# Attention turns of a transformer block: the indirect row stores in slots of their own, the parts of the maxima ahead of the last mask, the key rotation first, and the first parts of keys and queries one slot later

## The chip, the core and the metric

One core of one Trainium2 chip runs the whole program. The metric is the device time of one execution in microseconds. Five kinds of engine work side by side, each through its own list of instructions in order: TensorE (PE, with its weight loads PEld) multiplies matrices, VectorE (DVE), ScalarE (ACT) and GpSimd (POOL) work on tiles, and SyncE (SP) issues most DMA transfers. They meet only at semaphores: an instruction that has to wait holds up everything behind it on its own engine.

## The reference, cut to what matters

The block has two halves, each behind a modulated layer norm. The change lies in the second half, in its attention. B is 32 batches of 256 tokens with 128 features.

```
h = _layernorm(x) * (1 + cb) + sb
x = x + gb * _L0_ffn_ref(h, ...)

def _L0_ffn_ref(x, ...):
    x = x + mla_attention(rmsnorm(x, norm1_w), ...)
    x = x + moe(rmsnorm(x, norm2_w), ...)

def mla_attention(x, ...):
    q = heads(x @ Wq.T)                          # 16 heads of 8
    latent = layernorm(x @ Wdkv.T, ln_g, ln_b)   # 64 wide
    k, v = heads(latent @ Wuk.T), heads(latent @ Wuv.T)
    q, k = apply_rope(q), apply_rope(k)
    scores = where(causal, q @ k.T / sqrt(8), -inf)
    return merge(softmax(scores) @ v) @ Wo.T

def moe(x, ...):       # 4 experts, the one with the largest logit per token
```

## The kernel before, in words

The program has four stages: the linear attention of the first half (to about 480 us), the attention turns of the second half (about 480 to 1150 us), the expert stage on rows sorted by expert, and the output. Only the second is touched.

**Turns and slots.** A batch passes through eight turns; in turn `i` the engines work on batch i+4 (`NORM`), i+3 (`PROJ`: projections, query rotation), i+2 (`STACK`: the parts of the keys, and the loads of both stacks), i+1 (`MAXI`: row maxima), i (`PROB`: exponentials, first half), i-1 (`LATE`: second half), i-2 (`TAIL`: output projection, residual, router logits) and i-3 (`ROUTE`: each token's row in the sorted array, and the store to it). `turns(...)` unrolls 10 turns at the start and the rest at the end; the 21 between are a loop whose pass holds 3 turns. Each engine has its own `body(i, on_)`, which goes through eight slots j = 0 to 7, and within a slot through its steps in the order in which they are written. That order, written out by hand, is the schedule; nothing is reordered.

**Score precision.** Queries and keys are split into three bf16 parts that add up to the f32 value. GpSimd adds the two halves of a rotation into `rt` (`rotated`, L1058). ScalarE writes part 0 as the bf16 copy of `rt` (`part(…, a=0, …)`, L1150), VectorE forms the remainder `rr` (`rest_of`, L1302), ScalarE writes part 1 from it, and VectorE writes part 2 as `rr` minus part 1 (`last_part`, L1349). `x` is 0 for queries, 1 for keys. SyncE stores every part to `parts_dram` (`part_store`, L936) and loads the stacks `qs` and `ks` from there in the batch's `STACK` turn (L969, L970, L972). `max_mm` in the next turn is the first to need them.

**Maxima.** TensorE writes 12 groups of scores with the mask added (`scores_for_max`, L1570 to L1582), VectorE takes their negated maxima (`maximum`, L1278). GpSimd splits them into three bf16 parts (`largest_in_parts`, L1045 to L1051), TensorE transposes these (L1637), ScalarE copies them into `nT` (L1184), SyncE stores `nT` to `negmax_dram` (L951) and loads it back as three rows of `qs` (L959). The second set of score matmuls (`scores_for_exp`, L1534 and L1538) then gives scores minus maximum. Its first group waits for that load, `negmax_in`; it stands at the head of slot 4 of TensorE. ScalarE takes the exponentials (L1138), two groups in even slots and one in odd ones, GpSimd zeroes the upper triangle of the diagonal blocks (`keys_after_queries`, L1036, once a slot), and TensorE multiplies with the values (`values`, L1557, in odd slots).

**SyncE's order in a turn**, which decides when the transfers go:

```
part_store(i + STACK, 1, 0)
sp.dma_start(... negmax_dram <- nT ...)            # L951
part_store(i + STACK, 1, 1)
part_store(i + STACK, 1, 2)
sp.dma_start(qs[...] <- negmax_dram ...)           # L959
sp.dma_start(...)                                  # L969, L970, L972: the stacks
part_store(i + PROJ, 0, a)   for a in range(3)
```

`part_store(s, x, a)` begins with a wait for `p0_ready`, `p1_ready` or `parts_ready` of that part.

**Rows.** VectorE's `place_rows` (slot 1, L1329 to L1342) writes `row_at`; GpSimd writes the token's number beside the row (L1090, slot 6) and stores the two tiles of 128 rows with one indirect DMA each (L1105, slot 6). These are issued by GpSimd itself.

**Other steps of VectorE that the prediction names**: `xn` (L1367) and the statistics of the latent `la_st` (L1262), `rotate` (L1295, the product with cosine and sine, from PSUM), `choose` (L1307 to L1321, the router's five small instructions), `normalised` (L1286, L1289, which gives `on`).

Of the kernel before, what the change touches and what calls it, by code (L numbers as in the profile page):

```python
# [19 lines left out]
TB = T // P  # L20
# [697 lines left out]
def feed_forward(nc, out, x_res, ident, mhalf, rowmod_dram, constants):  # L718
# [21 lines left out]
    with ExitStack() as ctx:  # L740
# [275 lines left out]
        def _(pool):  # L1016
# [43 lines left out]
            def body(i, on_):  # L1060
                for j in range(SLOTS):
                    lag, p = probability_step(j)
                    if j == 0 and on_(STACK):
                        rotated(i + STACK, 1)
                    if on_(lag):
                        keys_after_queries(i + lag, p // 2, p % 2)
                    if j == 1 and on_(NORM):
                        s = i + NORM
                        rstd(s, ln_mv[:, :, 1], ln_ve, ln_rs, EPS, 1.0, "f_mean", "f_eps", "f_rstd", "f_xn")
                    if j == 2 and on_(NORM):  # L1070
                        s = i + NORM
                        pool.wait_ge(mod_in, 16 * (s.n + 1))
                        wait(pool, "f_xn", s)
                        pool.tensor_tensor(xc[:, :, :], xn[:, :, :], mod_bc[:, 1:2, :].broadcast_to([P, TB, D]), ALU.mult)\
                            .then_inc(S["f_scaled"], 1)
                        wait(pool, "f_scaled", s)
                        pool.tensor_tensor(r_res[:, bass.ts(s.n, TB), :], xc[:, :, :],
                                           mod_bc[:, 0:1, :].broadcast_to([P, TB, D]), ALU.add).then_inc(S["h_ready2"], 1)
                    if j == 3 and on_(PROJ):
                        s = i + PROJ  # L1080
                        rstd(s, la_mv[:, :, 1], la_ve, la_rs, EPS, 1.0, "la_mean", "la_eps", "la_rstd", "la_ready")
                    if j == 4 and on_(TAIL):
                        s = i + TAIL
                        rstd(s, s2[:, :], s2e, s2r, EPS_RMS, 1.0 / D, "t_sq", "t_eps", "t_rstd", "a2_ready")
                    if j == 6 and on_(TAIL):
                        s = i + TAIL
                        if not isinstance(s.n, int) or s.n > 2:
                            pool.wait_ge(rows_out, 16 * TB * (s.n + -2))
                        apart(pool)
                        pool.tensor_tensor(a2[s.par][:, :, D], token[:, bass.ts(s.n, TB)], keep1[:, 0:TB], ALU.mult).then_inc(S["number_ready"], 1)  # L1090
                    if j == 4 and on_(PROJ):
                        rotated(i + PROJ, 0)
                    if j == 5 and on_(NORM):
                        s = i + NORM
                        rstd(s, s1[:, :], s1e, s1r, EPS_RMS, 1.0 / D, "f_sq", "f_eps2", "f_rstd2", "a1_ready")
                    if j == 7 and on_(MAXI):
                        largest_in_parts(i + MAXI)
                    if j == 6 and on_(ROUTE):

                        s = i + ROUTE  # L1100
                        wait(pool, "row_at_ready", s)
                        wait(pool, "number_ready", s)
                        apart(pool)
                        for t in range(TB):
                            pool.indirect_dma_start(rows_dram[:, :], bass.IndirectOffsetOnAxis(row_at[:, t:t + 1], 0),  # L1105
                                                    a2[s.par][:, t, :], None).then_inc(rows_out, 16)
            turns(pool, body, *BATCH_TURNS)
# [18 lines left out]
        def _(act):  # L1126
# [38 lines left out]
            def body(i, on_):  # L1165
                for j in range(SLOTS):
                    lag, p = probability_step(j)
                    if on_(lag):
                        for g in ((3 * (p // 2), 3 * (p // 2) + 1) if p % 2 == 0 else (3 * (p // 2) + 2,)):
                            exponentials(i + lag, g)  # L1170
                    if j == 0 and on_(PROJ):
                        s = i + PROJ
                        copied(s, "a1Tp", ("q_mm", s + -1), a1T[:, :], PS[:, MB, 0:T], "a1T_ready")
                    if j == 0 and on_(TAIL):
                        s = i + TAIL
                        copied(s, "onTp", ("wo_mm", s + -1), onT[:, :], PS[:, MB, T:2 * T], "onT_ready")
                    if j == 0 and on_(STACK):
                        part(i + STACK, 1, 0, rt, "rt_ready", "p0_ready")
                    if j == 1 and on_(PROB):
                        s = i + PROB  # L1180
                        wait(act, "nTp", s)
                        if not isinstance(s.n, int) or s.n > 0:
                            act.wait_ge(negmax_out, 16 * s.n)
                        act.activation(nT[:, :], PS[0:3 * MH, MB, T:T + T // 2].bitcast(BF16), ACT.Copy)\  # L1184
                           .then_inc(S["nT_ready"], 1)
                    if j == 1 and on_(STACK):
                        part(i + STACK, 1, 1, rr, "rr1_ready", "p1_ready")
                    if j == 2 and on_(LATE):
                        values_out(i + LATE, 0)
                    if j == 3 and on_(TAIL):  # L1190
                        squares(i + TAIL, "r_ready", "t_eps", sqk, s2, "t_sq")
                    if j == 4 and on_(NORM):
                        squares(i + NORM, "h_ready2", "f_eps2", sqj, s1, "f_sq")
                    if j == 4 and on_(PROJ):
                        part(i + PROJ, 0, 0, rt, "rt_ready", "p0_ready")
                    if j == 5 and on_(PROJ):
                        s = i + PROJ
                        wait(act, "laTp", s)
                        wait(act, "v_mm", s + -3)
                        act.activation(laT[s.par][0:LAT, :], PS[0:LAT, RB, 0:T], ACT.Identity, scale=lng[:, 0:1],  # L1200
                                       bias=lnb[:, 0:1]).then_inc(S["laT_ready"], 1)
                        part(s, 0, 1, rr, "rr1_ready", "p1_ready")
                    if j == 6 and on_(TAIL):
                        s = i + TAIL
                        copied(s, "a2Tp", ("lg_mm", s + -1), a2T[:, :], PS[:, MB, T:2 * T], "a2T_ready")
                    if j == 6 and on_(LATE):
                        values_out(i + LATE, 1)
                    if j == 7 and on_(NORM):
                        s = i + NORM
                        wait(act, "f_rstd2", s)  # L1210
                        wait(act, "a1Tp", s + -1)
                        apart(act)
                        for t in range(TB):
                            act.activation(a1[:, t, :], r_res[:, bass.ts(s.n, TB), :][:, t, :],
                                           ACT.Copy, scale=s1r[:, t:t + 1]).then_inc(S["a1_ready"], 1)
                    if j == 5 and on_(PROB):
                        s = i + PROB
                        wait(act, "v_mm", s)
                        wait(act, "pv_done", s + -2)
                        heads = PS[:, WB, 0:T].rearrange("p (t r e c d) -> p (t r) e c d", t=TB, r=2, e=2, c=4)  # L1220
                        for e in range(2):
                            act.activation(v1[s.par][:, :, :, e, :, 16 * e:16 * e + MD].rearrange("p t r c d -> p (t r) c d"),
                                           heads[:, :, e], ACT.Copy).then_inc(S["v_ready"], 1)
# [23 lines left out]
        def _(dve):  # L1247
# [104 lines left out]
            def body(i, on_):  # L1352
                for j in range(SLOTS):
                    lat = PS[:, MB, 0:TB * LAT].rearrange("p (t c) -> p t c", t=TB)
                    if j == 1 and on_(STACK):
                        rest_of(i + STACK, 1)
                    if j == 2 and on_(STACK):
                        last_part(i + STACK, 1)
                    if j == 1 and on_(NORM):
                        s = i + NORM  # L1360
# [33 lines left out]
                        place_rows(i + ROUTE)  # L1394
                    if j == 3 and on_(PROJ):
                        rotate(i + PROJ, 0, "q_mm")
                    if j == 5 and on_(PROJ):
                        rest_of(i + PROJ, 0)
                    if j == 6 and on_(PROJ):
                        last_part(i + PROJ, 0)  # L1400
                    if j == 7 and on_(TAIL):
                        choose(i + TAIL)
                    if j == 7 and on_(PROJ):
                        rotate(i + PROJ, 1, "k_mm")
                    if j == 7 and on_(LATE):
                        normalised(i + LATE)
                    for g in MAXIMA[j][1:] if on_(MAXI) else ():
# [391 lines left out]
```

## Time and profile before

| | us |
|---|---|
| median of 3 runs | 1374.25 |
| lowest and highest run | 1372.28, 1376.09 |
| the profiled execution's own time | 1373.22 |
| its span in the profile | 1371.0 |
| mean granted clock of TensorE | 0.937 |
| busy: PE, DVE, ACT, POOL | 1076.1, 969.5, 642.8, 658.1 |
| attention turns in the loop | about 600 to 1022 |

The span is the time from the first to the last instruction in the profile; the 2.2 us between it and the execution's time lie around it. The other views: the waits name an instruction and what released it; the chain of waits is followed back from the last instruction, so that its pieces are the work and the transfers that set the end; a timeline lists merged instructions with, in brackets, how long the engine was idle before them and what ended that. "issue" is time in which the engine waited for nothing that the profile shows.

### The profile page before, as it was taken

The numbers are of one execution on the slowest core, as the hardware profiler recorded it, in microseconds if no ns is written. First come the engines' busy times: TensorE is split into PE (matmuls) and PEld (weight loads), VectorE is DVE, ScalarE is ACT, GpSimd is POOL, SyncE is SP. The second block draws the span as 40 slices with busy tenths as digits, with TensorE's granted clock in tenths as the row PEclk, the third lists the DMA queues.
The fourth block names the chain that finished last, engine by engine and source line by source line (L and its number), as shares of the span: only waits on it lengthen the run. The fifth ranks groups of instructions, "written<-read, shape, count | busy, mean of one in ns | idle before, by whom it ended". The sixth has DMA issues, their size and how long they took to land.

```text
span 1371.0 us, 34018 instructions
## 1 busy us (share of the span) xinstructions
PE 1076.1 (78%) x9664; PEld 770.8 (56%) x9664; DVE 969.5 (71%) x2464; ACT 642.8 (47%) x1553; POOL 658.1 (48%) x1056
## 2 busy tenths in 40 slices
PE   3778888888875378888888888888888873999950
PEld 1456455454644246565566656666566552999950
DVE  2858788777874478887887877887887733555547
ACT  2433444545341236566565656656556551444420
POOL 0522222122222547677677777777676553344420
PEclk9889999999997589999999999999999995999985
DMA  7100000000000354434434434434443401221138
GB/s 215 37 5 5 8 4 8 4 8 4 4 8 4 74 113 105 94 90 101 93 91 95 102 85 92 104 89 92 99 96 87 82 11 30 56 57 54 57 89 245
DMA packets 112770, 92.43 MB, mean 67 GB/s; under 512 B 12739, under 2 KB 104547, under 8 KB 109318
## 3 DMA queue, kind: packets, MB, share of 16 engines
q1 hardware_dynamic: 108358, 82.75, 25.6%
q0 software_dynamic: 4352, 8.96, 2.0%
q8 instruction: 28, 0.46, 0.1%
q14 instruction: 32, 0.26, 0.1%
HBM read 51.44 MB, written 39.44 MB: 66 GB/s over the span
## 4 chain that ended last, share of the span: by engine, by line
PE 18%; issue 14%; POOL 12%; DVE 8%; DMA 7%; ACT 6%; SPq 1%; POOLq 1%; ACTq 1%; DVEq 0%
PE PS L1745 5%; PE PS L1732 5%; ACT pexp L1138 4%; DMA qs<-negmax_dram 3%; POOL rt L1058 3%; POOL rows_dram L1105 2%; POOL pexp L1036 2%; PE PS L1742 1%; DVE nm L1278 1%; ACT parts L1150 1%; PE PS L1534 1%; DMA rt<-rowmod_dram 1%; DMA o_sb<-y_dram 1%; PE PS L1557 1%; PE PS L1521 1%
## 5 line engine op out<-in xcount | busy, mean ns | idle before, releaser
L1278 DVE TENSOR_REDUCE nm<-PS 128x2 f32<-128x512 f32 (+1 forms) x384 | 255.6, 684 | 76.5 <-PE PS L1574 43.4
L1138 ACT ACTIVATE pexp<-PS 128x512 f32<-128x512 f32 x384 | 214.0, 592 | 115.5 <-PE PS L1534 71.6
L1036 POOL TENSOR_SCALAR_AFFINE_SELECT pexp<-pexp 128x512 f32<-128x512 f32 x256 | 164.0, 641 | 111.3 <-ACT pexp L1138 110.4
L1121 POOL DMA_INDIRECT y_dram<-rt,to x68 | 66.7, 980 | 103.4 <-ACT rt L1237 80.5
L1557 PE MATMUL PS<-pexp,v 128*32 128x256 f32 (+1 forms) x2048 | 110.4, 333 | 1.3 <-ACT o_sb L1144 0.9
L1582 PE MATMUL PS<-ks,qs 128*128 128x256 bf16 x512 | 99.4, 277 | 0.0
L1534 PE MATMUL PS<-qs,ks 128*128 128x256 bf16 x512 | 83.0, 278 | 12.3 <-DMA qs<-negmax_dram 11.0
L1577 PE MATMUL PS<-above_sb,ident_b 128*128 128x256 bf16 x256 | 71.7, 280 | 23.8 <-DVE nm L1278 20.7
L221 POOL TENSOR_SCALAR ln_ve<-ln_mv 128x4 f32<-128x4 f32 x16 | 3.7, 230 | 168.5 <-DVE ln_mv L367 168.5
L564 PE MATMUL PS<-qg_bd,kg 128*128 128x512 f32 x128 | 59.1, 604 | 26.9 <-DVE sg L429 25.1
L1557 PEld LDWEIGHTS PS<-pexp,v 128*32 128x32 f32 x2048 | 53.8, 109 | 45.3 <-issue 19.2
L1745 PE MATMUL PS<-pexp 128*128 128x128 f32 x544 | 76.7, 285 | 0.0
L1105 POOL DMA_INDIRECT rows_dram<-a,row_at x64 | 65.0, 1015 | 23.1 <-issue 19.8
L1732 PE MATMUL PS<-o_sb,pexp 128*128 128x128 f32 x544 | 75.2, 281 | 0.0
L237 POOL TENSOR_TENSOR x_res<-x_res,yg 128x512 f32 (+1 forms) x16 | 20.3, 1266 | 108.8 <-DVE yg L403 108.8
L1150 ACT ACTIVATE parts<-rt 128x256 bf16<-128x256 f32 x64 | 26.7, 416 | 97.6 <-POOL rt L1058 97.5
L1242 ACT ACTIVATE pexp<-PS 128x512 f32<-128x512 f32 x68 | 40.6, 597 | 59.6 <-PE PS L1745 45.3
L550 PE MATMUL PS<-wvg,hT 128*128 128x512 f32 x128 | 60.8, 619 | 9.7 <-DVE og L472 9.7
L1475 DVE COPY pexp<-w 128x512 f32 x68 | 32.7, 481 | 49.8 <-PE PS L1745 34.2
L1745 PEld LDWEIGHTS PS<-pexp 128*128 128x128 f32 x544 | 67.3, 195 | 0.0
L1732 PEld LDWEIGHTS PS<-o_sb,pexp 128*128 128x128 f32 x544 | 66.1, 192 | 0.4
L319 ACT ACTIVATE sq<-PS 128x1024 f32<-128x1024 f32 x16 | 16.4, 1025 | 103.9 <-PE PS L593 103.9
(235 smaller groups left out, 2901.4 us busy)
## 6 DMA issues: line engine op xcount, KB each, us to landing
parts_dram<-parts SPq DMA_DIRECT2D x64, 192.0 KB, 2.1
qs<-parts_dram SPq DMA_DIRECT2D x32, 384.0 KB
ks<-parts_dram SPq DMA_DIRECT2D x32, 384.0 KB
parts_dram<-parts SPq DMA_DIRECT2D x64, 128.0 KB, 1.8
pexp<-rows_dram SPq DMA_DIRECT2D x68, 64.5 KB, 1.8
mod_bc<-rowmod_dram SPq DMA_DIRECT2D x32, 128.0 KB
parts_dram<-parts SPq DMA_DIRECT2D x64, 64.0 KB, 1.5
o_sb<-y_dram SPq DMA_DIRECT2D x16, 256.0 KB, 3.8
```

The costliest lines, as they stand in the source:

```text
L550: pe.matmul(PS[:, 4 + j, :], hT[:, j * P:(j + 1) * P], wvg[:, :], start=True, stop=True)\
L1036: pool.affine_select(out=buf, in_=buf, compare_op=ALU.is_ge, fill=0.0, base=0, pattern=[[0, 4], [1, P]], channel_multiplier=-1).then_inc(S ...
L1105: pool.indirect_dma_start(rows_dram[:, :], bass.IndirectOffsetOnAxis(row_at[:, t:t + 1], 0), a2[s.par][:, t, :], None).then_inc(rows_out, 16)
L1121: pool.indirect_dma_start(y_dram[:, :], bass.IndirectOffsetOnAxis(to[n.c % 4][:, 0:1], 0), ys[n.c % 4][:, :], None).then_inc(y_out[n.c % 4 ...
L1138: act.activation(pexp[:, hg % 2, x * 512:(x + 1) * 512], PS[:, PB[g % 2], :], ACT.Exp, scale=float(MD) ** -0.5).then_inc(S["prob_ready"], 1)
L1278: dve.tensor_reduce(to, PS[:, XB[g % 2], :].rearrange("p (h k) -> p h k", h=heads), AX.X, ALU.max, negate=True)\
L1534: mm = pe.matmul(bank[:, c * T:(c + 1) * T], k[:, 4 * hg + 2 * x + c, 0:P], q[:, 4 * hg + 2 * x + c, :], start=True, stop=True)
L1557: mm = pe.matmul(PS[32 * c:32 * c + 32, OB, o], v1[s.par][:, kt, rd, e, c, :], pexp[:, hg % 2, pr], start=(kt == 0 and e == 0), stop=(kt = ...
L1577: pe.matmul(bank.rearrange("p (h k) -> p h k", h=2)[:, :, P:2 * P], ident_b[:, :], above[:, :].unsqueeze(1).broadcast_to([P, 2, P]), start ...
L1582: mm = pe.matmul(bank[:, c * T:(c + 1) * T], q[:, h, P:2 * P], k[:, h, :], start=False, stop=True, skip_group_check=True)
L1732: mm = pe.matmul(bank, hidT[n.par][:, m, :], w2_now[n.par][:, m, :], start=False, stop=(m == HT - 1))
L1745: mm = pe.matmul(PS[:, HB[n.par], m * P:(m + 1) * P], w1_now[n.par][:, m * P:(m + 1) * P], xsT[n.par][:, :], start=False, stop=True, skip_ ...
```

## The change

On GpSimd (`pool`), `largest_in_parts` moves from behind to ahead of the mask of slot 7, and the two indirect stores of a batch move from slot 6 into slots 3 and 5, one each. On ScalarE, keys' part 0 moves from slot 0 to slot 1 (behind the copy `nT`) and part 1 from slot 1 to 2; queries' part 0 moves from slot 4 to slot 5 (behind `laT`), part 1 from 5 to 6. On VectorE, the keys' remainder moves from slot 1 to slot 2 and their third part from slot 2 to slot 3, the queries' from 5 to 6 and from 6 to 7; the key rotation goes to the head of its slot 7, ahead of the third part of the queries and of `choose`. The programs of TensorE and SyncE are not in the diff.

```diff
@@ GpSimd, body
                     lag, p = probability_step(j)
+                    if j == 7 and on_(MAXI):
+                        largest_in_parts(i + MAXI)
                     if j == 0 and on_(STACK):
                         rotated(i + STACK, 1)
...
-                    if j == 7 and on_(MAXI):
-                        largest_in_parts(i + MAXI)
-                    if j == 6 and on_(ROUTE):
+                    if j in (3, 5) and on_(ROUTE):
 
                         s = i + ROUTE
                         wait(pool, "row_at_ready", s)
                         wait(pool, "number_ready", s)
                         apart(pool)
-                        for t in range(TB):
+                        for t in (j // 2 - 1,):
                             pool.indirect_dma_start(...)
@@ ScalarE, body
-                    if j == 0 and on_(STACK):
-                        part(i + STACK, 1, 0, rt, "rt_ready", "p0_ready")
...
                     if j == 1 and on_(STACK):
-                        part(i + STACK, 1, 1, rr, "rr1_ready", "p1_ready")
+                        part(i + STACK, 1, 0, rt, "rt_ready", "p0_ready")
                     if j == 2 and on_(LATE):
                         values_out(i + LATE, 0)
+                    if j == 2 and on_(STACK):
+                        part(i + STACK, 1, 1, rr, "rr1_ready", "p1_ready")
...
-                    if j == 4 and on_(PROJ):
-                        part(i + PROJ, 0, 0, rt, "rt_ready", "p0_ready")
                     if j == 5 and on_(PROJ):
...
-                        part(s, 0, 1, rr, "rr1_ready", "p1_ready")
+                        part(s, 0, 0, rt, "rt_ready", "p0_ready")
...
+                    if j == 6 and on_(PROJ):
+                        part(i + PROJ, 0, 1, rr, "rr1_ready", "p1_ready")
@@ VectorE, body
-                    if j == 1 and on_(STACK):
+                    if j == 2 and on_(STACK):
                         rest_of(i + STACK, 1)
-                    if j == 2 and on_(STACK):
+                    if j == 3 and on_(STACK):
                         last_part(i + STACK, 1)
...
-                    if j == 5 and on_(PROJ):
+                    if j == 6 and on_(PROJ):
                         rest_of(i + PROJ, 0)
-                    if j == 6 and on_(PROJ):
+                    if j == 7 and on_(PROJ):
+                        rotate(i + PROJ, 1, "k_mm")
                         last_part(i + PROJ, 0)
                     if j == 7 and on_(TAIL):
                         choose(i + TAIL)
-                    if j == 7 and on_(PROJ):
-                        rotate(i + PROJ, 1, "k_mm")
                     if j == 7 and on_(LATE):
                         normalised(i + LATE)
```

## Rows read from the trace of the kernel before

**Rows 1.** Busy us (instructions): PE, PEld, DVE, ACT, POOL; granted clock; DMA share; GB/s.

```profile
560.00:1080.00 520.00, 447.67 (x4686) 314.75 (x4683) 416.68 (x1148) 314.12 (x893) 370.86 (x687) 1.00 0.41 94
```

**Rows 2.** Waits, 560 to 1080 us: total, times, longest.

```profile
ACT parts L1150 <- POOL rt L1058: 83.8, 52, 3.0
...
DVE nm L1278 <- PE PS L1574: 36.8, 27, 1.4
...
DVE nm L1278 <- PE PS L1582: 23.7, 33, 1.0
...
DVE rr L1302 <- ACT parts L1150: 11.8, 23, 2.3
...
PEld PS L1534 <- DMA qs<-negmax_dram: 8.4, 17, 0.8
```

**Rows 3.** Chain of waits through one turn: start, length, what.

```profile
708.19 0.28 POOL rows_dram L1105
...
710.53 0.66 POOL pexp L1036
...
716.10 0.43 DVE parts L1349
...
717.26 2.29 DMA qs<-negmax_dram
...
719.59 0.41 PE PS L1534 x2
```

**Rows 4.** Timeline, TensorE, the first scores of slot 4: start, length, operation.

```profile
618.51 0.61 PE L1534 MATMUL PS<-qs,ks 128*128 128x256 bf16 x4 [0.68 <-DMA qs<-negmax_dram]
...
740.73 1.03 PE L1534 MATMUL PS<-qs,ks 128*128 128x256 bf16 x4 [0.81 <-DMA qs<-negmax_dram]
...
1004.80 0.61 PE L1534 MATMUL PS<-qs,ks 128*128 128x256 bf16 x4 [0.54 <-DMA qs<-negmax_dram]
```

**Rows 5.** Timeline, VectorE, slots 1 to 3 of two turns.

```profile
713.51 0.43 DVE L1302 TENSOR_TENSOR rr<-rt,parts 128x256 f32<-128x256 f32 x1 [0.27 <-ACT parts L1150]
713.85 0.48 DVE L1262 BATCH_NORM_STATS2 ln_st<-x_res 128x6 f32 x2
...
716.10 0.42 DVE L1349 TENSOR_TENSOR parts<-rr,parts 128x256 bf16<-128x256 f32 x1
716.45 0.99 DVE L1367 TENSOR_SCALAR xn<-x_res,ln_mv,ln_rs 128x128 f32 x2
...
718.88 0.35 DVE L1262 BATCH_NORM_STATS2 la_st<-PS 128x6 f32<-128x64 f32 x2
...
737.38 0.59 DVE L1367 TENSOR_SCALAR xn<-x_res,ln_mv,ln_rs 128x128 f32 x2
```

**Rows 6.** Timeline, slots 5 and 6, ScalarE, TensorE and VectorE.

```profile
723.93 0.42 ACT L1150 ACTIVATE parts<-rt 128x256 bf16<-128x256 f32 x1 [2.16 <-POOL rt L1058]
...
726.05 0.67 PE L1674 MATMUL PS<-laT,wuk 128*128 128x256 f32 x2 [0.45 <-ACT v L1222]
...
726.25 0.42 DVE L1349 TENSOR_TENSOR parts<-rr,parts 128x256 bf16<-128x256 f32 x1
...
727.52 0.69 DVE L1278 TENSOR_REDUCE nm<-PS 128x2 f32<-128x512 f32 x1 [0.85 <-PE PS L1582]
```

**Rows 7.** Timeline, GpSimd, the masks of slots 5 and 6.

```profile
725.00 0.64 POOL L1036 TENSOR_SCALAR_AFFINE_SELECT pexp<-pexp 128x512 f32<-128x512 f32 x1 [1.19 <-ACT pexp L1138]
...
727.04 0.64 POOL L1036 TENSOR_SCALAR_AFFINE_SELECT pexp<-pexp 128x512 f32<-128x512 f32 x1 [0.27 <-ACT pexp L1138]
```

**Rows 8.** The same columns, three stretches; granted clock 1.00 is 2.4 GHz.

```profile
737.30:740.70 3.40, 1.66 (x25) 0.82 (x22) 3.37 (x12) 1.29 (x5) 2.24 (x4) 1.00 0.18 43
740.70:744.10 3.40, 3.37 (x18) 2.76 (x19) 2.10 (x6) 1.66 (x6) 1.86 (x4) 0.50 1.04 183
488.40:495.30 6.90, 5.82 (x24) 3.92 (x25) 5.14 (x11) 1.98 (x5) 2.20 (x4) 0.53 0.63 119
```

**Rows 9.** One line's instructions: shortest, median, longest in ns, first and last start.

```profile
L1342 DVE CAST row_at<-rowf x32: 169/170/601, 553.5 to 1146.2; 128x2 uint32<-128x2 f32 x32
```


## The prediction

> **What bounds the kernel now.** I read the page first, then the busy time of the attention turns alone [rows 1], then who waited for whom there, then the chain of waits through one turn, then the timelines of the engines on it. In 560 to 1080 us TensorE works 448 of 520 us, VectorE 417, GpSimd 371, ScalarE 314: nobody is full, so it is the waits between them that set a turn. The largest is ScalarE waiting for GpSimd's addition `rt`, 83.8 us; VectorE waits for score blocks, 36.8 and 23.7 us; TensorE's weight load for `qs<-negmax_dram` only 8.4 us [rows 2]. That last one is small because it only just arrives late. The chain shows it: in this turn it runs through GpSimd's first indirect store at 708.19, the mask at 710.53, `rt`, then the third part of the keys (VectorE, 716.10), then the load of the maxima, 2.29 us, and ends at the score matmuls of slot 4 at 719.59 [rows 3]. Those matmuls start at 618.51 for one batch and at 1004.80 nineteen batches later [rows 4]: 386.3 / 19 = 20.33 us a turn.
>
> **Why the third part stands in front of the maxima.** SyncE issues in program order: store of K part 0, store of the maxima, stores of K parts 1 and 2, and only then the load of the maxima (L959). The load needs nothing of the keys but is queued behind `part_store(…, 1, 2)`, which waits for `last_part(…, 1)`. From the start of that subtraction to the first matmul is 719.59 - 716.10 = 3.49 us [rows 3]: 0.42 for it, the rest issue and landing. The diff leaves SyncE's program alone and moves `last_part(…, 1)` from the head of VectorE's slot 2 to the head of slot 3.
>
> **The change, part by part, per turn.**
> 1. *K third part a slot later.* `rest_of(…, 1)` takes its place at the head of slot 2 and costs the same, 0.43 against 0.42 [rows 5]. The third part now starts where the statistics `la_st` start today: 718.88 - 716.10 = 2.78 us later [rows 5]. In every third turn, the one that closes a pass of the loop, the two subtractions `xn` take 0.59 instead of 0.99 [rows 5], so 2.4 there; mean 2.65. SyncE's stores of K parts 1 and 2, the load of the maxima and the three stack loads behind it (L969 to L972) all go with it. The stack loads are wanted a whole turn later, so they are free. The load of the maxima is not: TensorE already waits for it, 0.54 and 0.68 us in the rows shown [rows 4], so nothing is left to swallow the shift. Below TensorE's wait are its own queue in slot 4 (diagonal scores, v, maxima groups 6 and 7), and VectorE and ScalarE behind those. **+2.65**, and it lies in the loop from one turn's slot 4 to the next.
> 2. *K first and second parts a slot later.* VectorE no longer waits in slot 1 for ScalarE's copy (0.27) nor does the subtraction there (713.85 would come 0.34 earlier; the subtraction itself is 0.43) [rows 5]. **-0.61.** ScalarE's exponential of slot 1 is no longer behind the wait for `rt`. The K part 0 store goes behind the copy of the maxima, so the store of the maxima goes out some 0.5 later; the load that needs it goes out 2.65 later, so that stays hidden.
> 3. *Q parts a slot later.* ScalarE stood 2.16 us before Q part 0, with the exponential, `laT` and the `v` copies behind it, and TensorE's key matmul waited 0.45 for the copy of `v` [rows 6]. Without it that matmul, maxima group 11 and the reduction behind it come about 0.55 earlier, out of the 0.85 that VectorE stands there. Bounds: 0 to 0.85; I take 0.55 as the 0.45 plus the little that the earlier exponentials give. But the Q third part (0.42, at 726.25) fills part of that idle time today and afterwards stands behind the key rotation, in a full stretch: +0.42. **-0.13.**
> 4. *Key rotation first.* It starts when group 11 is reduced instead of after the five small instructions of `choose`. They swap; `normalised`, for which TensorE waits next, comes after both. **0.**
> 5. *Indirect stores apart.* Today GpSimd spends 710.53 - 708.19 = 2.34 us on the pair [rows 3], ahead of mask, maxima parts and `rt`. One store (1.2, half of that) goes behind slot 3, where GpSimd will be waiting for slot 4's exponentials, which the late maxima push back. The other goes behind slot 5, ahead of the mask of slot 6, for which it waits 0.27 now [rows 7]; the earlier exponentials of item 3 use up the 1.19 us of slot 5 [rows 7]. So `rt` of the keys comes some 2 us earlier. But after the change nobody waits for it: its readers are a slot later. Its worth is already counted in item 2. **0.**
> 6. *Parts of the maxima ahead of the mask.* The mask takes 0.64 [rows 7], so they come that much earlier; the load is held by item 1, not by them. The mask itself comes later by four small instructions, and TensorE reads it only two slots on. **0.**
>
> The seventh cost is not in the diff: TensorE's clock. It will stand about 3 us before slot 4 (2.65 more than now). In one turn of the trace TensorE was busy 1.66 of 3.40 us and then ran 3.40 us at a granted clock of 0.50, that is 1.2 instead of 2.4 GHz [rows 8]; the four score matmuls took 1.03 instead of 0.61 us [rows 4]. So 0.42 in a turn where it happens; bounds 0 and 1.7 (half of the stretch, were TensorE the bound all through it). I take half of the 0.42, as if it happened every second turn, **+0.2**; were it every turn, the sum below would be 2.3 and the time 1443. The Trainium skill, "TensorE: Matmul & The Clock Gate", Part 1, says that the throttled clock is the default and that recent activity releases it; by that rule, the low level would come in most turns, which is the second rival below.
>
> Sum: 2.65 - 0.61 - 0.13 + 0.2 = **+2.1 us a turn**. Batches 0 to 29 have K parts ahead of their maxima, 30 turns: **+63 us**. The profiled execution took 1373.2 us (span 1371.0); 1436. The median of the runs is 1.0 above it, so 1437.
>
> One rule speaks against item 5. The cast `row_at` takes 0.17 us, at most 0.60 [rows 9], so now and then a VectorE copy meets something. Moved stores might meet VectorE's scalings: none of it up to 0.43 each; I take 0, as most casts are undisturbed; 0.43 for each of two stores in 30 turns would be +26, 1463. The Trainium skill, "SBUF — State Buffer", section "Who interferes with whom", says that GpSimd's descriptor writing and VectorE's copies and scalings in a 2-port mode exclude each other on one shared port pair; by it, item 5 would cost rather than be free. The sum without it stays 2.1.
>
> **Rivals.**
> - *The load is hidden anyway, and GpSimd was the bound (faster).* For it: the chain goes through the pair of stores in every turn, and ScalarE's 83.8 us. Then only the gains count: -0.74 x 30 = -22, **1352**. Place: the wait of the slot 4 scores for `negmax_dram`. It decides if that wait stays at the 0.5 to 0.7 of today. Against: SyncE's order and the 2.78. Chance 0.06.
> - *The clock falls each turn (slower still).* TensorE at 1.2 GHz through a stretch of 3.4 us with everything behind it costs 1.7 instead of 0.2: +1.5 x 30 on top, **1482**. A low stretch can even last 6.9 us [rows 8]. Against: one low stretch only between 560 and 1080 (mean clock 1.00 [rows 1]). Chance 0.09.
> - *It comes out even.* All of VectorE's waits would have to go: 36.8, 23.7 and 11.8 for the keys' copy over some 26 turns are 1.4 + 0.9 + 0.45 = 2.75 a turn [rows 2], as much as the 2.65. Against: the 1.4 is TensorE's transposes between `on` and the first maxima, untouched. **1374**, chance 0.05. (That the change does not do what it says can be left out: every moved line is in the turn that repeats.)
>
> **Chances.** My case 0.80, at 1437. Its own bounds: 2.4 - 0.61 - 0.85 at no clock loss gives +1 a turn, 1403; 2.78 - 0.2 + 0.42 gives +3, 1464. The range goes to **1402 to 1475**, so that half of the clock rival lies inside; outside are 0.11 of the first and third, 0.05 of the clock and a little of my case. Faster by over 0.3% 0.06, within 0.3% (about what a measurement of this kernel tells from no change) 0.05, slower by over 0.3% 0.89.
>
> **What would show it.** In the profile after: K's `parts` (VectorE) at the head of slot 3, the load of the maxima 1.2 us after its start, TensorE's wait for `qs<-negmax_dram` grown from 8.4 to some 80 us in the same stretch; turns of 22.4 us; ScalarE's wait for `rt` nearly gone; granted clock below 1.00 in some turns; GpSimd's stores out of the chain. Wrong if the wait for `negmax_dram` stays under 20 us, if VectorE reaches slot 2 over 1.5 us earlier after slot 4 than now, or if the turn is under 20.4 us.

## The result and the profile after

The changed kernel takes 1479.22 us (median of 4 runs, 1475.77 to 1483.83) against 1373.86 us before: ratio 1.0759, 95% interval 1.0727 to 1.0791. It is slower, by 105 us, where 63 us and at most 101 us were predicted. The direction and the place were right, the size was not.

The page of the changed kernel, span and the granted clock in 40 slices:

```profile
span 1482.0 us, 34057 instructions
...
PEclk9989999999975889888888989898888896899985
```

In the kernel before, the clock was full in nearly all of the attention turns. Now it is below that in most slices. The same stretch as in [rows 1], 560 to 1080 us, in the same columns:

```profile
560.00:1080.00 520.00, 414.01 (x3961) 303.16 (x3960) 369.44 (x978) 272.48 (x761) 330.42 (x585) 0.86 0.36 81
```

All engines do less in the same time, and the mean clock is 0.86 instead of 1.00. The waits of that stretch, to be held against [rows 2]:

```profile
POOL pexp L1036 <- ACT pexp L1138: 133.4, 87, 2.4
ACT pexp L1138 <- PE PS L1533: 126.7, 87, 3.7
DVE nm L1278 <- PE PS L1581: 105.3, 108, 2.5
PE PS L1533 <- DMA qs<-negmax_dram: 72.7, 22, 3.5
...
PEld PS L1533 <- DMA qs<-negmax_dram: 52.7, 15, 3.7
```

TensorE now waits 3.3 us a turn (72.7 / 22) for the load of the maxima, and the other engines wait for TensorE. ScalarE's 83.8 us for `rt` are gone from the list. One turn of VectorE's timeline around its slot 3 shows why the load is late. First the cast `row_at` of the turn of [rows 3, 5] in the kernel before, then the changed kernel:

```profile
716.00 0.17 DVE L1342 CAST row_at<-rowf 128x2 uint32<-128x2 f32 x1
```

```profile
779.26 0.17 DVE L1342 CAST row_at<-rowf 128x2 uint32<-128x2 f32 x1
779.50 0.42 DVE L1302 TENSOR_TENSOR rr<-rt,parts 128x256 f32<-128x256 f32 x1
...
782.38 0.57 DVE L1349 TENSOR_TENSOR parts<-rr,parts 128x256 bf16<-128x256 f32 x1
```

and SyncE's and TensorE's rows that follow from it (two answers of the timeline):

```profile
783.72 0.29 SPq L959 DMA_DIRECT2D qs<-negmax_dram  x1
...
786.15 1.03 PE L1533 MATMUL PS<-qs,ks 128*128 128x256 bf16 x4 [3.41 <-DMA qs<-negmax_dram]
```

The third part starts 3.12 us after `row_at` (782.38 - 779.26), where it was 0.10 (716.10 - 716.00); the load leaves 1.34 us after that, and the scores start 3.77 us after it (3.49 before).

The first scores of slot 4 start at 642.67 and, sixteen batches later, at 1024.85:

```profile
642.67 1.03 PE L1533 MATMUL PS<-qs,ks 128*128 128x256 bf16 x4 [3.32 <-DMA qs<-negmax_dram]
...
1024.85 1.03 PE L1533 MATMUL PS<-qs,ks 128*128 128x256 bf16 x4 [3.30 <-DMA qs<-negmax_dram]
```

That is 382.18 / 16 = 23.89 us a turn instead of 20.33, so 3.56 more; thirty such turns are 107 us. And in both turns the four matmuls take 1.03 us, as they did in one single turn before [rows 4]. The busy time and clock of two stretches of one turn (columns as in [rows 8]):

```profile
784.80:791.60 6.80, 5.45 (x30) 4.09 (x34) 3.53 (x8) 3.01 (x9) 4.12 (x8) 0.50 0.74 129
...
792.10:809.10 17.00, 12.96 (x152) 9.60 (x140) 13.27 (x40) 9.12 (x24) 10.86 (x21) 0.99 0.20 61
```

TensorE's clock is at the lower of its two levels for 6.8 us. It fell 1.3 us before the scores of slot 4 start, when TensorE had been idle for some 2 us, so that TensorE works for some 5.5 us at that level. Behind the load, the chain of waits in that place holds nothing but TensorE:

```profile
783.72 2.29 DMA qs<-negmax_dram
786.02 0.14 issue
786.15 1.03 PE PS L1533 x4
787.18 0.21 PE PS L1576
787.40 0.43 PE PS L1581 x2
787.83 0.85 PE PS L1659 x4
...
791.45 0.88 PE PS L1556 x16
792.34 0.37 PE PS L1520 x2
792.71 0.23 PE PS L1533 x2
```

From the first scores of slot 4 to those of slot 6 (792.54 on the timeline) it is 6.4 us.

### The profile page after: what moved, and what is told of

Its sections match the earlier page's. It is cut to its first block, busy times and chain, and to the rows that moved or that the text cites. A ratio compares the mean times of both kernels' runs of the same rounds, so it can differ in the third digit from the quotient of the medians.

```text
span 1482.0 us, 34057 instructions
## 1 busy us (share of the span) xinstructions
PE 1123.5 (76%) x9664; PEld 819.3 (55%) x9664; DVE 991.4 (67%) x2464; ACT 651.3 (44%) x1553; POOL 674.1 (45%) x1056
## 4 chain that ended last, share of the span: by engine, by line
PE 38%; DVE 11%; DMA 9%; issue 6%; ACT 3%; SPq 1%; POOL 1%; DVEq 0%; ACTq 0%; POOLq 0%
DMA qs<-negmax_dram 5%; PE PS L1744 4%; PE PS L1731 4%; PE PS L1581 4%; PE PS L1533 4%; PE PS L1556 4%; PE PS L1520 3%; PE PS L1576 2%; DVE parts L1349 2%; DVE nm L1278 2%; PE PS L1659 2%; PE PS L1569 2%; PE PS L1573 1%; DVE rt L1295 1%; ACT pexp L1138 1%
## 5 line engine op out<-in xcount | busy, mean ns | idle before, releaser
L1278 DVE TENSOR_REDUCE nm<-PS 128x2 f32<-128x512 f32 (+1 forms) x384 | 258.7, 687 | 194.7 <-PE PS L1581 148.4
L1036 POOL TENSOR_SCALAR_AFFINE_SELECT pexp<-pexp 128x512 f32<-128x512 f32 x256 | 171.6, 670 | 205.0 <-ACT pexp L1138 202.6
L1533 PE MATMUL PS<-qs,ks 128*128 128x256 bf16 x512 | 91.3, 309 | 100.0 <-DMA qs<-negmax_dram 100.0
L1581 PE MATMUL PS<-ks,qs 128*128 128x256 bf16 x512 | 127.7, 341 | 0.0
L1533 PEld LDWEIGHTS PS<-qs,ks 128*128 128x128 bf16 x512 | 46.2, 106 | 128.3 <-DMA qs<-negmax_dram 82.7
L1556 PE MATMUL PS<-pexp,v 128*32 128x256 f32 (+1 forms) x2048 | 115.6, 345 | 1.3 <-ACT o_sb L1144 0.9
L1576 PE MATMUL PS<-above_sb,ident_b 128*128 128x256 bf16 x256 | 87.5, 342 | 5.5 <-DVE nm L1278 5.1
L1105 POOL DMA_INDIRECT rows_dram<-a,row_at x64 | 67.7, 1058 | 21.5 <-issue 11.8
L1581 PEld LDWEIGHTS PS<-ks,qs 128*128 128x128 bf16 x512 | 62.7, 122 | 19.2
```

What stands on the lines that cost most here:

```text
L1036: pool.affine_select(out=buf, in_=buf, compare_op=ALU.is_ge, fill=0.0, base=0, pattern=[[0, 4], [1, P]], channel_multiplier=-1).then_inc(S ...
L1278: dve.tensor_reduce(to, PS[:, XB[g % 2], :].rearrange("p (h k) -> p h k", h=heads), AX.X, ALU.max, negate=True)\
L1533: mm = pe.matmul(bank[:, c * T:(c + 1) * T], k[:, 4 * hg + 2 * x + c, 0:P], q[:, 4 * hg + 2 * x + c, :], start=True, stop=True)
L1556: mm = pe.matmul(PS[32 * c:32 * c + 32, OB, o], v1[s.par][:, kt, rd, e, c, :], pexp[:, hg % 2, pr], start=(kt == 0 and e == 0), stop=(kt = ...
L1576: pe.matmul(bank.rearrange("p (h k) -> p h k", h=2)[:, :, P:2 * P], ident_b[:, :], above[:, :].unsqueeze(1).broadcast_to([P, 2, P]), start ...
L1581: mm = pe.matmul(bank[:, c * T:(c + 1) * T], q[:, h, P:2 * P], k[:, h, :], start=False, stop=True, skip_group_check=True)
```

## The experiments

Theory A is the prediction's: the load of the maxima is held by the keys' third part in SyncE's order. B to G and E2 are its rivals, each named in the expectation that uses it. Each ratio is against the kernel before, timed on the same chip. Because that kernel itself took 1372 to 1378 us from chip to chip, ratios are compared and not microseconds; 0.01 is 13.7 us.

**1. The load ahead of the third part, in the changed kernel.** One store changes its place in SyncE's `body`:

```diff
                 if on_(STACK):
                     part_store(i + STACK, 1, 1)
-                    part_store(i + STACK, 1, 2)
                 if on_(PROB):
                     ...
                     sp.dma_start(qs[s.par][KROWS:KROWS + 3, :, :]..., maxima...)
+                if on_(STACK):
+                    part_store(i + STACK, 1, 2)
```

> The changed kernel with one thing moved: SyncE's load of the maxima goes ahead of the store of the keys' third part. Theory A (the third part holds the load): the wait of TensorE before slot 4 falls from 3.3 us to about 1, the clock stays up, and the turn goes from 23.9 to 20 to 21 us; 30 turns give 1360 to 1400 us. Theory B (the later parts cost by themselves, through VectorE's slots, and the load only looks late): no more than 10 us gained, about 1470.

1404.29 us, ratio 1.0195 (1.0165 to 1.0226), clock 0.935 over the run. One moved store takes back 0.056 of the 0.076, so the third part did hold the load. It missed the 1400 of theory A by a little: TensorE still waits for the load (34.5 us in 560 to 1080, 25 times), and VectorE waits more for GpSimd's `s2r` than in the kernel before, 30.0 us against 11.8:

```profile
PE PS L1534 <- DMA qs<-negmax_dram: 34.5, 25, 3.2
DVE a L1390 <- POOL s2r L1030: 30.0, 24, 1.4
```

**2. The keys' parts alone, in the kernel before.** Only the hunks for `x = 1` on ScalarE and VectorE.

> The kernel before with only the keys' parts and their remainder a slot later, on ScalarE and VectorE. Theory A: this alone is the slowdown, 1460 to 1490 us, turns near 23.9 us. Theory C (it takes the indirect stores or the queries' parts as well): below 1430.

1450.73 us, 1.0536 (1.0508 to 1.0563). This alone is 0.054 of the 0.076. It lies between the two theories, short of the 1460 that A gave it and above the 1430 of C, so something is left for the other parts.

**3. The clock kept up in the changed kernel.**

```diff
-                if g == 0:
-                    pe.wait_ge(negmax_in, 16 * (s.n + 1))
...
+                if g == 0:
+                    for _ in range(12):
+                        pe.matmul(bank..., ident_b[:, :], above..., start=True, stop=True)
+                    pe.wait_ge(negmax_in, 16 * (s.n + 1))
```

> The changed kernel with 12 matmuls of constants ahead of TensorE's wait for the maxima, in the bank that the next scores overwrite; about 2.6 us of work in a gap of 3.3. Theory A with the clock as its second half: granted clock 1.00 in the turns, the stretch from the first scores of slot 4 to the cast row_at falls from 17.1 to about 16.0, the turn to 22.7, and the time to about 1443. Theory D (the low clock lies beside the path): the clock is up, the time stays within 10 us of 1479.

1450.23 us, 1.0532 (1.0505 to 1.0559). The timeline of TensorE, from the matmuls of constants to the scores of slot 6, and the stretch 560 to 1080:

```profile
788.89 2.77 PE L1531 MATMUL PS<-above_sb,ident_b 128*128 128x512 bf16 x12
792.14 0.61 PE L1536 MATMUL PS<-qs,ks 128*128 128x256 bf16 x4 [0.48 <-DMA qs<-negmax_dram]
...
797.22 0.41 PE L1520 MATMUL PS<-ident_sb,a 128*128 128x128 f32 x2 [1.28 <-DVE a L1389]
797.46 0.60 PE L1536 MATMUL PS<-qs,ks 128*128 128x256 bf16 x4
```

```profile
560.00:1080.00 520.00, 440.09 (x4444) 305.81 (x4442) 390.68 (x1030) 285.02 (x801) 344.58 (x620) 1.00 0.38 85
```

Twelve more matmuls a turn make the kernel faster by 0.0227, 31 us: the clock is 1.00, slot 4 to slot 6 takes 5.3 us instead of 6.4, and TensorE even has 1.28 us to spare in it. Here `row_at` stands at 808.05, 15.91 us after the scores at 792.14; in the changed kernel it was some 17.1. The 1443 that theory A gave was missed by 7 us. Theory D, that the low clock lies beside the path, falls.

**4. The load ahead, in the kernel before.** The same edit.

> The kernel before with the load of the maxima ahead of the store of the keys' third part. Theory A: the load now waits for its own store to land, 0.4 us earlier at most; TensorE waited 0.2 to 0.7 for it, so 0.2 to 0.4 a turn, 1362 to 1370 us. Theory B: nothing, 1374.

1366.18 us, 0.9930 (0.9906 to 0.9953). Theory A: the wait for the load is down to

```profile
PEld PS L1535 <- DMA qs<-negmax_dram: 2.2, 2, 2.0
```

**5. The store of the maxima first as well**, ahead of the keys' first part, on top of run 1.

> The changed kernel with the load of the maxima ahead of the store of the keys' third part, and the store of the maxima ahead of that of the keys' first part. Theory A: in the run with the load alone TensorE still waited 1.2 us a turn before slot 4; the store goes 0.9 us earlier and so does the load, so turns of 20.3 us and 1380 us. Theory E (the rest of the change, GpSimd's stores in slots 3 and 5 above all, costs by itself once the load is early): no earlier than 1395, with VectorE waiting for GpSimd's s2r.

1402.23 us, 1.0179 (1.0156 to 1.0201), the same as run 1. My expectation for theory A, 1380, was wrong, and both signs of theory E came: not below 1395, and 32.3 us of VectorE's wait for `s2r`. The rows of ScalarE and SyncE show besides that the load now stands behind the store of the keys' second part, whose copy ends at 793.36; the store leaves at 793.52 and the load at 794.13.

```profile
792.93 0.43 ACT L1151 ACTIVATE parts<-rr 128x256 bf16<-128x256 f32 x1
...
793.52 0.38 SPq L936 DMA_DIRECT2D parts_dram<-parts  x1
...
794.13 0.29 SPq L958 DMA_DIRECT2D qs<-negmax_dram  x1
```

That is the mechanism of theory A one store further up; how the 22 us above 1380 divide between the two, no run shows.

**6 and 7. The keys' parts back in the changed kernel; then with the load ahead too.**

> The changed kernel with the keys' parts and remainder back in their slots, everything else as changed. Theory A: ScalarE's and VectorE's waits for the keys' rotation go, 0.3 a turn gained on the kernel before: 1362 to 1374 us. Theory E: GpSimd's store in slot 3 delays s2r and with it VectorE and TensorE, 0.5 to 1 us a turn: 1390 to 1405 us.

> The same with the load of the maxima ahead of the keys' third part as well. Theory A: below the 1366 us of the kernel before with that load ahead, 1350 to 1362. Theory E: 1385 to 1400 us.

1390.47 us, 1.0097 (1.0071 to 1.0122), and 1390.58 us, 1.0095 (1.0072 to 1.0119), both in the ranges of theory E. What is left of the change without the keys' parts costs 13 us, and the early load no longer helps: something else is the bound. What has grown in run 6 is VectorE's wait for GpSimd's `s2r`, 32.6 us in 560 to 1080, where the kernel before had 11.8; run 9 tests it:

```profile
DVE a L1389 <- POOL s2r L1029: 32.6, 25, 1.4
```

**8. The clock kept up with the keys' parts alone.** Runs 2 and 3 combined.

> The kernel before with only the keys' parts a slot later, and 12 matmuls of constants ahead of TensorE's wait for the maxima. Theory A: granted clock 1.00 in the turns, and 1451 us falls by the clock's share, which is less than the 29 us of the whole change since only some of its turns ran at the low level: 1437 to 1443. Theory D (the clock has no part in this kernel): 1447 to 1453.

1449.08 us, 1.0526 (1.0503 to 1.0549), against 1.0536 without the matmuls: nothing clear of the intervals, although the mean clock of the turns was 0.92 in run 2 and is 1.00 here. Theory A's number missed, and the range of theory D was met. So a low clock does not cost in proportion to its time; see run 10.

**9. Keys' parts and stores back, load ahead**: the changed kernel's queries' parts, key rotation and early parts of the maxima, with the load ahead of the third part. The hunks for the keys and the load are those of runs 6 and 1; new are the stores:

```diff
-                    if j in (3, 5) and on_(ROUTE):
+                    if j == 6 and on_(ROUTE):
...
-                        for t in (j // 2 - 1,):
+                        for t in range(TB):
```

> The changed kernel with keys' parts and both indirect stores back in their slots, and the load of the maxima ahead of the keys' third part. Theory E (the store in slot 3 costs what was left over): the 1390.6 us with the stores apart falls to at most 1366, the time of the kernel before with that load ahead; 1350 to 1366. Theory F (the queries' parts or the key rotation cost it): stays above 1380.

1354.90 us, 0.9837 (0.9816 to 0.9858), faster than both kernels: 23 us below the one before on the same chip. Against run 7 only the stores moved, and that is 0.0258. VectorE's wait for `s2r` is down to 2.5 us. Theory E holds. TensorE does not wait before slot 4 in the rows shown (3.3 us in all of 560 to 1080), and a turn is (1003.12 - 638.14) / 19 = 19.21 us:

```profile
DVE a L1390 <- POOL s2r L1030: 2.5, 8, 0.9
```

```profile
638.14 0.61 PE L1534 MATMUL PS<-qs,ks 128*128 128x256 bf16 x4
```

```profile
1003.12 0.61 PE L1534 MATMUL PS<-qs,ks 128*128 128x256 bf16 x4
```

Against run 4 it is 0.0093 less. The queries' parts and the key rotation alone give 0.0026 (run 12); how much of the rest belongs to the early parts of the maxima, which no run changes alone, is not shown.

**10. Only the stores back in the changed kernel.**

> The changed kernel with both indirect stores back in slot 6, all else as changed. Theory E: the store in slot 3 is hidden while TensorE waits 3.3 us for the maxima, so the full-clock time is the same; what changes is only how often TensorE's clock is low. If the low level again takes 6.8 us of each turn, 1470 to 1485; if it falls as with the keys' parts alone (3.4 us in most turns), 1445 to 1455. Theory F: below 1440 is excluded by either.

1459.90 us, 1.0603 (1.0575 to 1.0632), between the two values expected. The mean clock of 560 to 1080 is 0.90:

```profile
560.00:1080.00 520.00, 411.71 (x4107) 304.13 (x4104) 377.55 (x1019) 284.45 (x795) 334.62 (x608) 0.90 0.38 84
```

Its turns differ. Of 17 between 600 and 1000 us, TensorE worked 3.2 us of the way from the first scores of slot 4 to `row_at` at the low level in nine, 5.8 us in six, and none of it in two; the way took 15.8, 16.8 and 15.5 us. So a short fall costs 0.2 us and a long one 1.3. That fits what TensorE has to spare ahead of slot 6 at full clock, 1.28 us in run 3 and 1.24 in run 13: of the 1.6 us that 3.2 us of work lose at half the clock (an estimate), most is covered, of the 2.9 us that 5.8 lose, less than half.

**11 and 12. Only the stores apart, and only the queries' parts with the key rotation first, in the kernel before.**

> The kernel before with only the two indirect stores in slots 3 and 5. Theory E: the store in slot 3 delays s2r by about 1 us, VectorE's a2 and TensorE's transposes with it; GpSimd gains 2.3 us before the keys' rotation and loses it earlier: 1380 to 1395 us. Theory G (GpSimd's pair of stores was the bound): 1345 to 1365.

> The kernel before with only the queries' parts and remainder a slot later and the key rotation first. Theory E: harmless or a little faster, 1362 to 1376 us, since TensorE's wait for the copy of v goes. Theory F: these cost what the changed kernel has over its keys' parts: 1385 to 1395.

1406.48 us, 1.0212 (1.0186 to 1.0238): more than expected. 1373.31 us, 0.9974 (0.9956 to 0.9991): a little faster, as expected. In run 11 the store of slot 3 stands right in front of the mask and, behind that, of `s2e` and `s2r`, for which VectorE then waits:

```profile
792.04 0.71 POOL L1029 TENSOR_TENSOR la_rs<-la_ve,mhalf 128x2 f32<-128x2 f32 x1 [0.15 <-POOL la_ve L1026]
792.93 1.06 POOL L1105 DMA_INDIRECT rows_dram<-a,row_at  x1 [0.18 <-issue]
794.01 0.65 POOL L1036 TENSOR_SCALAR_AFFINE_SELECT pexp<-pexp 128x512 f32<-128x512 f32 x1
...
795.09 0.72 POOL L1029 TENSOR_TENSOR s2r<-s2e,mhalf 128x2 f32<-128x2 f32 x1 [0.15 <-POOL s2e L1026]
...
795.84 0.75 DVE L1389 TENSOR_SCALAR a<-r_res,s2r 128x128 f32 x1 [1.27 <-POOL s2r L1029]
```

```profile
DVE a L1389 <- POOL s2r L1029: 32.4, 25, 1.4
```

**13. Stores together, clock kept up**, runs 10 and 3 combined.

> The changed kernel with both indirect stores back in slot 6 and the 12 matmuls of constants ahead of TensorE's wait for the maxima. Theory A with the clock: the stores cost nothing at full clock while TensorE waits for the maxima, so 1443 to 1451 us, as for the changed kernel with the same matmuls (1450.2); the 19 us between the stores apart (1479.2) and together (1459.9) then lie in the clock alone. Theory E2 (the stores apart cost by themselves also here): 1425 to 1438.

1442.72 us, 1.0519 (1.0482 to 1.0556), against 1.0532 with the stores apart: within the intervals the same. On the chip of run 3 that ratio would be 1448.6 us, in the range of theory A. Of the 0.0156 (21 us) between the changed kernel and run 10, 0.0143 go with the clock, 0.0227 less the 0.0084 between runs 10 and 13. The rest, 0.0013, is what the stores apart would cost by themselves while TensorE waits for the maxima. The intervals leave it open up to 8 us, and the profiled executions show some of it: from the first scores of slot 4 to `row_at` 15.57 us in the mean here, 15.92 in run 3 (each a single execution, and here the fastest of the four).

## Why the prediction was wrong

**The mechanism (part 1) was right.** Runs 1, 2 and 4 show it from three sides. Its size was somewhat low: predicted 2.65 us a turn. The third part moved from 0.10 us behind `row_at` (about 0.5 in the turn that closes a pass of the loop, 0.23 in the mean) to 3.12, so 2.89; the shorter third turn that I had counted on did not come. The way from there to the scores grew from 3.55 to 3.67 in the mean. Together 0.36 more than predicted, 11 us.

**Parts 2 to 4 came out near the forecast in sum.** Predicted -0.74 a turn up to the next `row_at`; at full clock that way is 15.92 us (run 3) against 16.55 in the mean before, so -0.63. (These means are over the turns between 600 and 1020 us.) Parts 3 and 4 alone are run 12, 0.9974, that is 4 us for the 4 forecast. But the pieces differ from the forecast. The keys alone at full clock (run 8) take the way to 15.66, which is -0.89 for the -0.61 of part 2; all but the stores apart (run 13) gives 15.57, and the stores apart bring it back to 15.92. So a gain that was priced too low and a cost that was priced at nothing made up for each other, and part of the agreement is luck.

**The step that failed is the seventh cost, the clock.** It was priced at 0.2 us a turn, as one slow set of scores in every second turn. The runs give 1.2: 17.1 against 15.92 us, and 31 us in all between the changed kernel and run 3. I read the 0.42 off the one slow set of four matmuls in [rows 4] and took it as the whole price. But the low level came in every turn, it stayed for 6.8 us and not 3.4, and it fell on the stretch right behind the late load, where, as the chain shows, TensorE alone is the path. The second rival had the right picture (a fall in every turn, a low stretch of 6.9 us already in [rows 8]) but a chance of 0.09 only. That its 1482 us lies so near is in part luck: its clock cost 1.7 us a turn where 1.2 were measured, and the rest of its sum was about as much too low. I held the single low stretch of the kernel before against it; that kernel had no gap over 1 us in its loop, while the forecast itself made one of 3 us in each turn. That was the wrong evidence: the idle time to be judged was that of the kernel after. The Trainium skill's rule ("TensorE: Matmul & The Clock Gate", Part 1) that the throttled clock is the default and activity releases it agrees with run 3, where matmuls of constants brought 0.86 to 1.00.

**Part 5 was priced at nothing, and held only as far as it went.** At full clock the stores apart cost the changed kernel at most 8 us by the ratios (1.0532 against 1.0519), since TensorE waits anyway. But they decide how long the clock stays low. The mean clock gives the low time of a turn as 2 x (1 - clock) x turn: 2 x 0.14 x 23.9 = 6.7 us in the changed kernel, 2 x 0.10 x 23.0 = 4.6 in run 10, 2 x 0.08 x 22.6 = 3.6 in run 2. Their prices are 31, 12 and 1 us by the ratios, each to within 4 to 6 us; by the way from the slot 4 scores to `row_at` (1.18, 0.58 and 0.17 us a turn) they are 35, 17 and 5. And in the kernel before, where nothing covers them, the stores apart cost 0.0212, 29 us (run 11). "GpSimd will be waiting there" was true of the kernel after and not of GpSimd's slot as such. The store of slot 3, 1.06 us in GpSimd's order ahead of `s2r`, explains the longer wait for `s2r`; the store of slot 5 was not moved alone. VectorE's scaling `la`, which lies beside the store of slot 3, takes 0.34 us in run 11 as it did before. The mutual exclusion of GpSimd's descriptor writing and VectorE's scalings that the prediction took from the Trainium skill ("SBUF — State Buffer", section "Who interferes with whom") does not show in it:

```profile
L1380 DVE TENSOR_SCALAR la<-PS,la_mv,la_rs x64: 332/336/345, 463.6 to 1090.6; 128x64 f32<-128x64 f32 x64
```

```profile
L1380 DVE TENSOR_SCALAR la<-PS,la_mv,la_rs x64: 334/340/346, 464.0 to 1065.4; 128x64 f32<-128x64 f32 x64
```

The sum with the measured sizes: 2.89 + 0.12 - 0.63 + 1.2 = 3.58 a turn, against 3.56 read off the trace; times 30, 107 us.

Of the rivals, the faster one fell with its own sign: the wait of the slot 4 scores did not stay at 0.5 to 0.7 us but grew to 3.3. Run 4 shows that all that wait was worth about 10 us in the kernel before, and in run 11 taking the pair of stores out of GpSimd's slot 6 made that kernel slower, although its chain of waits ran through the pair. Why the clock stays low for 6.8 us in each turn of the changed kernel, and mostly for about half of that in run 2 with a gap as long, was not settled.

## What to carry to other kernels

Before a step is moved later, look at what the queue that reads its result issues behind it: here a store that nobody waited for stood in front of a load that TensorE did wait for, and moving that store was worth 0.056 in one kernel and 0.007 in the other. Judge the clock by the idle gaps that the changed kernel will have, and price a fall by the stretch of TensorE's work that follows the gap on the path, less the time that TensorE has to spare in it, and not by one instruction. A step put into another engine's idle time is free only as long as what makes that engine idle stays.

## What was not expected of the hardware

More work made the kernel faster: twelve matmuls of constants a turn, 2.77 us of them, took 31 us off 1479. And low clock time has no fixed price: 3.6 us of it a turn cost 1 us over the whole run, with an interval that reaches to 6, and 6.7 us a turn cost 31.
